# First layer's output begun with row block 4, and attention times U in 32x32 diagonal blocks

### Which function is being tuned?

```python
# layer 0: causal softmax attention of 16 heads of 16, the output projection, then a network with 8 experts
attn = jax.nn.softmax(logits, axis=-1)
...
gated = attn * gate[:, None, None, :]
out = jnp.einsum('bhqk,bkhd->bqhd', gated, V).reshape(B, S, E)
return out @ Wo + bo
...
x = x + ga * _L0_attn_ref(h, ...)
h = _layernorm(x, axis=-1) * (1 + cb) + sb
x = x + gb * _L0_ffn_ref(h, ...)

# layer 1: delta rule in chunks of 32 rows, 4 heads of 64
def step(S, xs):
    qi, ki, ui, wi, g = xs
    attn = qi @ jnp.swapaxes(ki, -1, -2) * tril_inc
    u_t = ui - wi @ S
    o_i = qi @ S + attn @ u_t
    S_new = g[..., None, None] * S + jnp.einsum('bhck,bhcv->bhkv', ki, u_t)
    return (S_new, o_i)
```

### Which lines change?

Row blocks are worked in the order 4, 5, 6, 7, 0, 1, 2, 3. Block 4 is loaded by the attention's own SyncE program once the last head has stored it, into a buffer that was the third key tile, and divided by VectorE at the end of its attention program. The wait for the last stores and the inversion of the sums move. In the recurrence, attention times U is done in 32x32 blocks, and VectorE takes the turned quantised tile before it masks atm. Some front tiles share the buffers of spent weights, and the front clears less.

```diff
 # attention, SyncE
                     store(h, 0, j, CH - 1 - j, first_out[j])
+                    if isinstance(h, int) and h == H - 1 and j == TILES - 1:
+                        sp.wait_ge(first_out[j], 16 * H + 16)
+                        first_loads(sp)
...
             for j in range(TILES):
                 sp.wait_ge(first_out[j], 16 * H + 16)
-            sp.wait_ge(last_out, 64 * H + 128)
...
+FIRST = G // 2
+class FirstGroup:
+    def __init__(self, sem, buffer, ot_dram):
+        both = buffer[:].rearrange("p (a h n) -> p a h n", a=2, h=EH)
+        self.OTg, self.LB = both[:, 0, :, :], both[:, 1, :, :]
...
+    def load_first(self, sp):
+        self.load(sp, FIRST, self.ot3[:, DH:DH + 1, :])
+    def divide_first(self, nc, dve):
+        dve.wait_ge(self.ol, 64)
+        nc.vector.reciprocal(self.LB, self.LB).then_inc(self.first_rec, 1)
+        dve.wait_ge(self.first_rec, 1)
+        nc.vector.tensor_tensor(self.OTg, self.OTg, self.LB, ALU.mult).then_inc(self.divided, 1)
...
 # layer0_out, SyncE
-            load(0, ot3[:, DH:DH + 1, :])
+            sp.wait_ge(last_out, 64 * H + 128)
             sp.dma_start(den[:], ot3[:, DH, :].rearrange("h (b n) -> h b n", n=512)).then_inc(sums, 16)
             if later_loads:
                 later_loads(sp)
...
             sp.wait_ge(sums, 17)
             sp.dma_start(inv_dram.rearrange("h (b n) -> h b n", n=512), den[:]).then_inc(sums, 16)
             sp.wait_ge(sums, 33)
-            with sp.Fori(1, G) as g:
+            def load(g, q):
                 sp.wait_ge(fmd, FM(g - 1, "wo"))
                 sp.sem_inc(sheld, 1)
-                load(g, inv_rows)
+                first_group.load(sp, q, inv_rows)
+            with sp.Fori(1, G - FIRST) as g:
+                load(g, g + FIRST)
+            with sp.Fori(G - FIRST, G) as g:
+                load(g, g - (G - FIRST))
...
 # layer0_out, VectorE
-            first_division()
-            residual(0)
-            normalise(0)
-            with dve.Fori(0, G - 1) as g:
+            dve.sem_inc(fvd, 1)
+            residual(0, FIRST)
+            normalise(0, FIRST)
+            invert_sums()
+            def turn(g, q, following):
                 route(g)
                 for i in range(4):
                     gate_hidden(g, i)
                     if i == 1:
                         divide(g + 1)
...
+            with dve.Fori(0, G - FIRST - 1) as g:
+                turn(g, g + FIRST, g + FIRST + 1)
+            turn(G - FIRST - 1, G - 1, 0)
+            with dve.Fori(G - FIRST, G - 1) as g:
+                turn(g, g - (G - FIRST), g - (G - FIRST) + 1)
...
 # layer1_front
-            for b in range(2):
-                nc.gpsimd.memset(hT[b][:], 0.0)
-            nc.gpsimd.memset(pre[:], 0.0).then_inc(cleared, 1)
+            nc.gpsimd.memset(hT[1][:, :, 512:], 0.0)
+            nc.gpsimd.memset(pre[:, :, 512:], 0.0).then_inc(cleared, 1)
...
 # recurrence, VectorE's turn
                 if first:
                     t_s(2 * i, 0, 1)
-                    f_at(2 * i + 1, 1)
                 if three:
                     take_turned(i - 3)
+                if first:
+                    f_at(2 * i + 1, 1)
...
 # recurrence, TensorE
             def t_ob(t, b):
                 pe.wait_ge(at_, AT(t - 1, "O"))
+                pe.sem_inc(theld, 1)
                 for h in range(HB):
-                    last = nc.tensor.matmul(op[:, h % 2, (h // 2) * DK:(h // 2) * DK + DK], atm[b][:, h, :],
-                                            UW[b][:, h, 0:DK], start=(h < 2), stop=False, skip_group_check=True)
+                    for c in range(CT):
+                        r = slice(C * c, C * c + C)
+                        last = nc.tensor.matmul(op[r, h % 2, (h // 2) * DK:(h // 2) * DK + DK], atm[b][r, h, r],
+                                                UW[b][r, h, 0:DK], start=(h < 2), stop=False, skip_group_check=True)
                 last.then_inc(mt_, 1)
...
 # build
+            after_attention = early("after_attention", [P, S // 2], F32)
+            last_rows = early("last_rows", [P, 512], F32)
+            last_out = sem("last_out")
+            first_group = FirstGroup(sem, after_attention, ot)
+            def after_max(dve):
+                scale0(dve)
+                first_group.divide_first(nc, dve)
```

More of the change, by code:

```diff
@@ L462, in on_pool, with attention @@
         pool.wait_ge(pd, 19)
-def attention(nc, k, d, sem, v17, qk_dram, ot_dram, gate=None, later_loads=None, after_max=None):
+def attention(nc, k, d, sem, v17, qk_dram, ot_dram, gate, later_loads, after_max, after_attention, last_rows, last_out,
+              first_loads):
     ROWS = 6 * DH
@@ L524, in ps @@
             return st.enter_context(nc.psum_tensor(f"attn_{n}", s, t))
-        KX = [sb(f"KX{b}", [P, S], BF16) for b in range(NB)]
+        KX = [sb(f"KX{b}", [P, S], BF16) for b in range(NB - 1)] + [after_attention[:].bitcast(BF16)]
         QX = [sb(f"QX{b}", [P, S], BF16) for b in range(NB)]
@@ L528, in attention @@
         PT = [sb(f"PT{b}", [P, BLK]) for b in range(NPT)]
-        OS = [sb(f"OS{b}", [P, 512]) for b in range(2)]
+        OS = [sb("OS0", [P, 512]), last_rows]
         maskf = sb("maskf", [P, 2, P]); maskb = sb("maskb", [P, 2, P], BF16)
@@ L542, in attention @@
         exp_scores, exp_done, pv_done = sem("exp_scores"), sem("exp_done"), sem("pv_done")
-        o_evac, first_out, last_out = sem("o_evac"), [sem(f"first_out{j}") for j in range(TILES)], sem("last_out")
+        o_evac, first_out = sem("o_evac"), [sem(f"first_out{j}") for j in range(TILES)]
         sheld = sem("attn_sp_held")
@@ L821, with load @@
 NEXP = 8
+FIRST = G // 2
[3 more added lines that the diff above has]
+        self.OTg, self.LB = both[:, 0, :, :], both[:, 1, :, :]
+        self.ot3 = ot_dram.rearrange("(h r) q -> h r q", r=DH + 1)
+        self.ol, self.first_rec, self.divided = sem("attn_loaded"), sem("first_reciprocals"), sem("first_divided")
+    def load(self, sp, q, factors):
+        cols = bass.ds(q * 512, 512)
+        for h in range(EH):
+            hs = slice(8 * h, 8 * h + 8)
+            sp.dma_start(self.OTg[:, h, :], self.ot3[hs, 0:DH, cols]).then_inc(self.ol, 16)
+            sp.dma_start(self.LB[:, h, :], factors[hs, :, cols].broadcast_to([8, DH, 512])).then_inc(self.ol, 16)
+    def load_first(self, sp):
[5 more added lines that the diff above has]
+        nc.vector.tensor_tensor(self.OTg, self.OTg, self.LB, ALU.mult).then_inc(self.divided, 1)
 def layer0_weights(nc, k, d, sb, sem, x_res, w2):
@@ L857, in layer0_weights, with layer0_out @@
     return (wo, w_in, w_so, w2, wg, bg, lower, scaled), issue, scale
-def layer0_out(nc, k, d, sem, x_res, ot_dram, inv_dram, weights, later_loads=None):
+def layer0_out(nc, k, d, sem, x_res, inv_dram, weights, later_loads, first_group, last_out):
     FV = Steps("att", "x1", "stats", "aggr", "rstd", "xn", back=0)
@@ L878, in layer0_out @@
         wo, w_in, w_so, w2, wg, bg, lower, scaled = weights
-        OTg = sb("OTg", [P, EH, 512]); LB = sb("LB", [P, EH, 512]); den = sb("den", [P, 512])
+        OTg, LB, ot3, ol = first_group.OTg, first_group.LB, first_group.ot3, first_group.ol
+        den = sb("den", [P, 512])
         st6 = sb("st6", [P, J, 6]); mv = sb("mv", [P, J, 2]); sd = sb("sd", [P, J]); rs = sb("rs", [P, J])
@@ L888, in layer0_out @@
         eps_set = sem("eps_set")
-        ol, sums, first_rec = sem("attn_loaded"), sem("sums"), sem("first_reciprocals")
+        sums = sem("sums")
         vd, ad, md, held = sem("p3_dve"), sem("p3_act"), sem("p3_pe"), sem("p3_held")
@@ L893, in layer0_out @@
         block = st.enter_context(nc.Block())
-        ot3 = ot_dram.rearrange("(h r) q -> h r q", r=DH + 1)
         @block.sync
@@ L959, in divide, with invert_sums, residual @@
                 dve.wait_ge(ol, 64 * g + 64)
[L960 to L967, removed]
+                nc.vector.tensor_tensor(OTg, OTg, LB, ALU.mult).then_inc(fvd, 1)
+            def invert_sums():
                 dve.wait_ge(sums, 16)
                 nc.vector.reciprocal(den[:], den[:]).then_inc(sums, 1)
-            def residual(g):
-                xt = x_res[:, bass.ds(g * J, J), :]
+            def residual(g, q):
+                xt = x_res[:, bass.ds(q * J, J), :]
                 dve.wait_ge(fmd, FM(g, "wo"))
@@ L987, in residual, with normalise @@
                 last.then_inc(fvd, 1)
-            def normalise(g):
-                xt = x_res[:, bass.ds(g * J, J), :]
+            def normalise(g, q):
+                xt = x_res[:, bass.ds(q * J, J), :]
                 dve.wait_ge(fad, FA(g, "std"))
@@ L1033, in gate_hidden, with experts @@
                                         ALU.mult).then_inc(vd, 1)
-            def experts(g, j):
-                xt = x_res[:, bass.ds(g * J, J), :]
+            def experts(g, j, q):
+                xt = x_res[:, bass.ds(q * J, J), :]
                 dve.wait_ge(md, M(g, f"sh_{j}"))
@@ L1057, in _ @@
                         divide(g + 1)
```

(23 more changed lines are left out.)

### Where does the old version spend its time?

One profiled execution on the slowest core, in us unless ns is written; L12 is line 12 of the kernel. 1 busy time (PEld: TensorE's weight loads), 2 busy tenths in 40 slices (PEclk: granted clock), 3 DMA queues, 4 the chain that ended last, 5 costly groups with the idle time before them and its releaser, 6 DMA issues. The chain is left out here.

```text
span 3085.7 us, 91077 instructions
## 1 busy us (share of the span) xinstructions
PE 2676.6 (87%) x35080; PEld 1642.8 (53%) x35080; DVE 2270.2 (74%) x4339; ACT 1582.0 (51%) x2164; POOL 374.7 (12%) x341
## 2 busy tenths in 40 slices
PE   6869999899989998999999777999977778229997
PEld 3322566666656665567556424555535555117765
DVE  3539899799979987998989705565657897775776
ACT  2320677677767776777767671111115666204442
POOL 1245000000000000000000200000002222202333
PEclk9985899999999999999999897999988888659998
DMA  4244011101111011110110001000001222313341
GB/s 139 72 98 81 3 27 27 27 5 26 26 27 26 6 26 26 27 27 5 26 26 7 6 11 55 14 27 16 11 2 45 65 72 78 112 40 108 103 112 54
DMA packets 130633, 130.27 MB, mean 42 GB/s; under 512 B 76418, under 2 KB 107780, under 8 KB 125060
## 3 DMA queue, kind: packets, MB, share of 16 engines
q1 hardware_dynamic: 124548, 120.93, 16.6%
q10 hardware_dynamic: 4224, 4.19, 0.4%
q0 software_dynamic: 1536, 0.40, 0.1%
HBM read 78.41 MB, written 46.66 MB: 41 GB/s over the span
## 5 line engine op out<-in xcount | busy, mean ns | idle before, releaser
L677 DVE TENSOR_REDUCE attn_pm<-attn_MS 128x1 f32<-128x512 f32 (+3 forms) x2304 | 1334.0, 638 | 189.1 <-PE attn_MS L721 162.1
L661 ACT ACTIVATE attn_PT<-attn_ES 128x1024 f32<-128x1024 f32 (+5 forms) x1152 | 1039.1, 951 | 372.9 <-PE attn_ES L756 370.3
L721 PE MATMUL attn_MS<-attn_KX,attn_QX 96*32 96x512 bf16 (+11 forms) x9216 | 1038.3, 375 | 11.1 <-DVE attn_pm L677 5.6
L756 PE MATMUL attn_ES<-attn_QX,attn_KX 99*32 99x512 bf16 (+8 forms) x9216 | 773.0, 362 | 51.2 <-issue 20.1
L771 PE MATMUL attn_OP<-attn_PT,attn_VH 128*17 128x512 f32 (+3 forms) x4608 | 648.5, 565 | 0.2 <-ACT attn_PT L661 0.2
L721 PEld LDWEIGHTS attn_MS<-attn_KX,attn_QX 96*32 96x32 bf16 x9216 | 411.6, 97 | 300.7 <-issue 128.3
L756 PEld LDWEIGHTS attn_ES<-attn_QX,attn_KX 99*32 99x32 bf16 x9216 | 376.6, 97 | 194.7 <-ACT attn_PT L661 55.4
L1131 PE MATMUL l0out_ring<-l0out_w,l0out_sT 128*128 128x512 f32 x512 | 224.9, 592 | 0.0
L771 PEld LDWEIGHTS attn_OP<-attn_PT,attn_VH 128*17 128x17 f32 x4608 | 189.8, 98 | 48.9 <-issue 3.1
L716 PE MATMUL attn_MS<-attn_maskb,identb 128*32 128x128 bf16 (+3 forms) x2048 | 168.6, 206 | 37.8 <-DMA attn_QX<-qk_parts 25.4
L609 POOL TENSOR_SCALAR attn_parts<-attn_nmT 32x128 bf16<-32x128 f32 x16 | 22.6, 1411 | 1387.9 <-DVE attn_nmT L686 1387.9
(11 more groups left out here) (278 smaller groups left out, 2952.9 us busy)
## 6 DMA issues: line engine op xcount, KB each, us to landing
attn_KX<-qk_parts SPq DMA_DIRECT2D x96, 128.0 KB, 6.9
attn_QX<-qk_parts SPq DMA_DIRECT2D x96, 128.0 KB, 7.6
vk_beta<-front_vk SPq DMA_DIRECT2D x8, 1024.0 KB, 3.9
kq_transposed<-front_qkG SPq DMA_DIRECT2D x8, 1024.0 KB, 4.5
delta_VK<-vk_beta SPq DMA_DIRECT2D x32, 256.0 KB, 2.8
delta_QK<-kq_transposed SPq DMA_DIRECT2D x32, 256.0 KB, 2.9
attn_out<-attn_OS SPq DMA_DIRECT2D x128, 34.0 KB
x_res<-in_L_attn_x_dram ACTq DMA_DIRECT2D x8, 512.0 KB, 8.2
```

The lines of the kernel that those rows point to most:

```text
L661: nc.scalar.activation(PT[u % NPT][:, 512 - wa:512 + wb], ES[half][:, 512 - wa:512 + wb], ACT.Exp, scale=DH ** -0.5).then_inc(exp_done, 1)
L677: nc.vector.tensor_reduce(pm[r][:, i, c:c + 1], MS[slot][:, 0:w], AX.X, ALU.max).then_inc(max_taken, 1)
L721: last = nc.tensor.matmul(MS[slot][r, 0:seen], QX[b][0:ROWS, i * P + 32 * g:i * P + 32 * g + 32], KX[b][0:ROWS, 512 * c:512 * c + seen], s ...
L756: last = nc.tensor.matmul(ES[half][r, o + past:o + w], KX[b][0:MAXR, kt * P + 32 * g:kt * P + 32 * g + 32], QX[b][0:MAXR, a + past:a + w], ...
```

### What were the times without the change?

| | |
|---|---|
| time, median of 3 runs | 3087.31 us (3075.47 to 3087.85) |
| profiled execution: time, span | 3087.55 us, 3085.7 us |
| busy share of the span: TensorE, weight loads | 87%, 53% |
| VectorE, ScalarE, GpSimd | 74%, 51%, 12% |
| 1745 to 1838 us (last head): TensorE, VectorE busy of 93 us | 73.30, 12.03 us |
| 1838 to 1872 us (handover): TensorE, VectorE busy of 34 us | 6.55, 11.71 us |
| 2670 to 3085 us (recurrence and the inverse before it): TensorE, VectorE busy of 415 us | 300.80, 284.86 us |

### What was expected?

Two places were taken to set the end: the handover from attention to the first layer's output, and TensorE's in-order time in the recurrence. 20 - 2 + 21 + 4 = 43 us less gave 3045 us, range 3031 to 3062.

### What happened to the run time?

The kernel now needs 1.4% less time.

The changed kernel takes 3039.18 us, the median of 4 runs (3037.02 to 3044.48), beside 3085.86 us for the kernel before: 46.7 us less. The ratio of the two is put at 0.9861 with a 95% interval of 0.9838 to 0.9884; the medians alone give 0.9849, inside it. The median lies in the forecast range of 3031 to 3062 us. The profiled execution has a span of 3035.2 us.

What follows compares the result with a forecast made beforehand.

Steps and rivals of the forecast that it cites:

- forecast sum of 43 us: Whole kernel: 20 from the handover, minus 2 given back, plus 21 from attention times U, plus 4 from the turned tile.
- The handover's 20 us: Between attention's last copy and Wo's first matmul: Wo should start near 1845 instead of 1864.79, 20 us earlier.
- some 5 us of the 9 between copy and first load: At the handover: the part read as ending one block and starting the next, which would stay after the change.
- The 1 to 3 us to be given back: After the handover: sums' inverse stored and second block's loads landed in less time, taking 1 to 3 us back.
- Attention times U: 21 us forecast: In the recurrence: 32x32 blocks cost 0.46 us a tile instead of 1.13, 0.67 less 32 times, 21 us.
- TensorE's own time sets the turn: In the recurrence: matmuls run in order with hardly a gap, so TensorE's time, not VectorE's input, sets each turn.
- the price of the small blocks: In the recurrence: sixteen diagonal blocks make 32 instructions a tile like the output product, so 0.46 us a tile.
- The turned tile before the mask: 4 us forecast: In the recurrence: taking the turned tile before atm removes part of 7.0 us of waits, 4 us.
- The front's clears "should cost nothing": In the second layer's front: smaller clears, like the shared buffers, should cost nothing.
- The way to slower: In the recurrence: small matmuls don't overlap, 0.14 us each, 3.3 us more 32 times, about 3170 us; slower 0.03.
- both mechanisms: Handover: load, reciprocal, division and store wait lie on the path. Recurrence: TensorE's in-order time sets the turn.

### Why was the prediction right?

The main cause of the gain is the handover from attention to the first layer's output. Between the copy of the last attention rows and the first matmul with Wo TensorE had nothing to do for 26.7 us; with row block 4 loaded and divided inside attention's last head, and the wait for the last stores moved behind the end of the attention program, it is 2.7 us. (Wo is attention's output weights.) With the handover alone put back, the kernel took 3067.06 us, 27.9 more than the changed kernel's 3039.18, and the gap in its trace was 27.5 us. The second cause is the recurrence, 17.7 us shorter (323.5 to 305.8): with attention times U alone put back it took 318.4 us, and with the old masking order put back (and the front's old clears, which act in another stage) 310.7.

Point by point, the terms of the forecast sum of 43 us (46.7 were measured):

- **The handover's 20 us were 24.** The mechanism was right; the mis-sized step was "some 5 us of the 9 between copy and first load" for ending one block (an engine's program for a stage) and starting the next. With only the wait for the last stores put back, Wo began 9.4 us after the copy, and SyncE waited 6.7 us for that landing. Without the wait, the next block's first instruction comes 0.6 us after the stores have been issued (1837.05 to 1837.66). The landing was left some 2 us by that reading; the first store of the last head, alone, did take 2.6 us, but the four last ones go out together. The trace of the kernel before had the number already, in SyncE's own waits (who waited for whom: us in total, times, longest):

```profile
SPq L594 <- DMA attn_out<-attn_OS: 6.6, 1, 6.6
```

- **The 1 to 3 us to be given back were not.** The forecast feared that the second block's loads would now come late. VectorE did wait 4.52 us for them, but TensorE was busy with the first block's network until then and stood still for 0.37 us. In the five other traces of the new form in which Wo's first matmuls ran as slowly as before, it took 424.1 to 424.3 us from Wo to the second layer's front, against 424.12 before. This timeline of the changed kernel shows the two waits:

```profile
1868.56 1.22 DVE L989 TENSOR_TENSOR after_attention<-after_attention 128x1024 f32<-128x1024 f32 x1 [4.52 <-DMA after_attention<-inverse_sums]
...
1869.84 2.43 PE L1113 MATMUL l0out_tp<-l0out_wo,after_attention 128*128 128x256 f32 x10 [0.37 <-DVE after_attention L989]
```

- **Attention times U: 21 us forecast, 12.6 measured.** That TensorE's own time sets the turn was right: from attention times U's start to the next matmul's it took 0.45 us less in each of 32 tiles, 14.4 us, and 12.6 of them showed at the end. The failed step was the price of the small blocks: it was taken from the output product, because both are 32 instructions a tile (0.46 us), and it was 0.65; with that price the forecast's own sum gives 15 us. Half as many instructions in 64x64 blocks took 0.68, and another order over the banks of PSUM, where the results go, 0.66. So neither the count of instructions nor two neighbours in one bank was the measure. At least two things differ from the output product: eight instructions fall on each position of the array (the rows and columns that a block takes) where it has four, and the weight loads took 0.49 us a tile where its own took 0.29. Which of the two sets the price stays open.
- **The turned tile before the mask: 4 us forecast, 4.9 measured.** TensorE's idle time before the matmul that waits for the turned tile fell from 7.0 to 2.6 us, and with the old order put back it was 7.0 again and the recurrence 4.9 us longer.
- **The front's clears "should cost nothing": they gave 2.5 us.** The term was put at nothing without a reason given. VectorE doesn't wait for the clears by a semaphore, but its first small instruction ran 3.02 us instead of 0.17 beside them, and with the clears put back the front's first transposes came 10.71 us after its start again instead of 8.25.
- **The way to slower didn't occur:** the small matmuls do overlap. 32 of them take 0.58 us to the next start, 0.018 each, not 0.14.

By the traces the terms measure 24.0 + 12.6 + 4.9 + 2.5 = 44 us. Attention times U fell 8 us short of the forecast; 4 more from the handover, the 2 not given back, 2.5 from the clears and 1 from the masking order made up for it. That the total came so near is luck; that both mechanisms were named is not. The profiled spans differ by 50.5 us: 3.0 more lie ahead of the last copy and 2.6 in a faster clock at Wo's matmuls, and neither is a sure part of the gain.

### What carries over to other kernels?

Where one stage ends in a store and the next begins with a load of the same data, look for a piece that is finished early, begin the next stage with it, and let the wait for the last stores stand only before what reads them. Size a landing from a wait of SyncE's own in the trace, not from the gap between two engines' instructions. And don't price a small matmul by another group that happens to have as many instructions: look at how many fall on one position of the array, and at how long their weight loads take.

### What did the runs show of the hardware?

Four stores of 17 rows that were issued together landed as if one behind the other. SyncE waited 2.6 us for one alone and 6.2 to 6.7 for four, and in the changed kernel's 2 us windows from 1836 to 1842 the DMA engines' mean busy share was 0.06 to 0.08, about one engine of 16:

```profile
1836.00:1838.00 2.00, 0.13 (x1) 0.13 (x2) 0.00 (x0) 0.00 (x0) 0.10 (x1) 1.00 0.06 12
1838.00:1840.00 2.00, 2.00 (x10) 1.77 (x11) 0.00 (x0) 1.28 (x1) 0.00 (x0) 1.00 0.08 22
1840.00:1842.00 2.00, 1.59 (x8) 1.06 (x6) 0.38 (x1) 0.00 (x0) 0.00 (x0) 1.00 0.06 23
```

(Columns: window, its length, busy us and instructions of PE, PEld, DVE, ACT and POOL, granted TensorE clock, DMA share, GB/s.) The Trainium skill, DMA: Bandwidth & Descriptors, "Why a DMA increments its semaphore by 16 and not by 1", says that such a transfer is spread over the largest number of engines up to 16 that divides the sizes of its outermost dimensions, which for 17 rows is one. The share agrees with it; a store of 16 rows and one beside it was not tried.

With the front's old clears put back, a VectorE instruction on a 128x4 tile took 3.02 us while GpSimd cleared its tiles, and ended at 2271.92, as the last clear ended (2271.89); without those clears it took 0.17. The Trainium skill, GPSIMD Engine Reference, "1. Specifications", says that GpSimd's interfaces to SBUF are shared with VectorE, and names instructions in a two-port mode or with two inputs in SBUF. The trace agrees in that VectorE was held up; it doesn't show which mode this instruction ran in.

Wo's sixteen matmuls took 6.51 us before, at a granted clock of 0.55 in the window around them, and 3.72 in the profile of the changed kernel, at 1.00, the higher of the two levels (2.4 GHz). But after the same pause of 2.8 us they took 6.48 us with attention times U put back, at 0.66:

```profile
1841.00:1851.00 10.00, 6.68 (x24) 4.92 (x16) 0.49 (x1) 1.88 (x2) 0.10 (x1) 0.66 0.05 15
```

In the other three runs with a pause of 2.7 to 2.9 us between copy and Wo it was 6.55 to 6.64. So after the same pause the clock was high in one trace and low in four; the 2.6 us by which the stage from Wo to the front was shorter in the one profile (421.54 against 424.12) are no sure part of the gain. What decides it was not tried.
